# A hybrid layer stack on eight cores: four attention tiles are normed one stage earlier, and four x tiles are loaded ahead of weights

### Which function is being tuned?

```python
x = x + mamba(layernorm(x), ...)          # W_in, conv, scan, W_out
x = x + ffn(layernorm(x), w_gate, w_up, w_down)
x = x + attn(layernorm(x), W)
x = x + ffn(layernorm(x), w_gate, w_up, w_down)

def ffn(x, w_gate, w_up, w_down):         # hidden 3072, int weights * 1/127
    return (silu(x @ wg.T) * (x @ wu.T)) @ wd.T

def attn(x, W):                           # x is the normed input, one head of 1024
    K, V = split(x @ W.T)
    return x + softmax(causal(x @ K.T)) @ V
```

### What was edited?

Attention's tiles 0 to 3 join the ring as a fifth "ln" group of the first FFN: they are loaded from xs2 into xr, normed at hi 2 to 13 of the last chunk's gate and up, and transposed into xnt[1], which serves as the first quarter of attention's transposed input. The groups that stay between the down products are then tiles 4 to 9 instead of 0 to 5, and attention keeps groups 5 to 7. The residual buffers cr0 and cr1 move to the 8 KB that this frees. In the second FFN, three x tiles are loaded before its last 16 gate and up weights, and the fourth before its down weights. The last attention tile's product writes PSUM banks 2 and 3 instead of 4 and 5; it no longer waits for the tile before it to be read out, and the wait for all of attention's output moves from before the second FFN to its second hidden block.

```diff
-    axnt = sb("axnt", F0 + 32768, 16384, BF16)
+    axc = [xnt[1]] + [sb(f"axnt{c}", F0 + 32768 + (c - 1) * 8192, 4096, BF16) for c in (1, 2, 3)]
...
-            if c + 1 < NKF:
+            if c + 1 < NKF + (f == 0):
                 ring += [(f, "ln", c + 1, tt) for tt in range(4)]
             ring += [(f, "res", c, tt) for tt in range(4)]
...
         def load_a(t):
-            if t >= 3:
-                e.wait_ge(a_xn, t - 2)
+            if t >= 7:
+                e.wait_ge(a_xn, t - 6)
...
+        for tt in range(4):
+            load_x(0, "ln", 4, tt)
         for tt in range(3):
             load_x(0, "res", 3, tt)
         e.wait_ge(f_h, 4 * NH)
         for slot, n in stored(0, 2):
             e.wait_ge(d_fst[slot], 16 * n)
-        for t in range(3):
+        for t in range(4, 7):
             load_a(t)
         load_x(0, "res", 3, 3)
-        for t in range(3, 12):
+        for t in range(7, 12):
             load_a(t)
         for slot, n in stored(0, 3):
             e.wait_ge(d_fst[slot], 16 * n)
...
         for q in range(9, NT):
             load_core(q)
+        for tt in range(3):
+            e.wait_ge(d_ast[4 + tt], 16)
+            load_x(1, "ln", 1, tt)
         e.wait_ge(a_sc, NT)
+        for s in range(2):
+            e.wait_ge(d_ast[s], 16 * 2)
         for hi in range(8, NH):
             load_gate_up(1, hi)
         e.wait_ge(a_av, NT)
+        e.wait_ge(d_ast[7], 16)
+        load_x(1, "ln", 1, 3)
         for hi in range(NH):
             load_down(1, hi)
         for s in range(9):
             e.wait_ge(d_ast[s], 16 * (2 if s < 7 else 1))
-        for c in range(NKF):
+        for tt in range(4):
+            load_x(1, "res", 0, tt)
+        for c in range(1, NKF):
             load_chunk(1, c)
...
# TensorE
+            if f == 1 and c == 0 and hi == 1:
+                e.wait_ge(a_x3, NT)
...
                     if f == 0 and c == 3 and tt >= 1:
-                        a_transpose(tt - 1)
+                        a_transpose(tt + 1)
...
-                if 2 * c + 3 < 8:
-                    a_transpose(2 * c + 3)
+                if c < 2:
+                    a_transpose(2 * c + 5)
                 values(c)
-                if 2 * c + 4 < 8:
-                    a_transpose(2 * c + 4)
+                if c == 0:
+                    a_transpose(6)
...
-                    if q >= 1:
+                    if 1 <= q < NT - 1:
                         e.wait_ge(a_x3, q)
                     for half in range(2):
                         for ci in range(q + 1):
-                            i = e.matmul(psb[4 + half], probt[q % 2][:, ci * P:(ci + 1) * P],
+                            i = e.matmul(psb[(2 if q == NT - 1 else 4) + half], probt[q % 2][:, ci * P:(ci + 1) * P],
...
         attention()
-        e.wait_ge(a_x3, NT)
         ffn(1)
...
# VectorE, first FFN
+                    elif f == 0 and c == 3:
+                        if hi in (2, 10):
+                            h_stats(hi // 8)
+                        if hi in (5, 13):
+                            h_norm(hi // 8)
+                        if hi in (8, 16):
+                            f_evac(0, NKF, hi // 8 - 1)
...
                 if f == 0 and c == 3:
-                    a_stats(0)
-                    a_norm(0)
+                    a_stats(2)
+                    a_norm(2)
                     residual(f, c, 0)
-                    a_stats(1)
-                    a_evac(0)
-                    a_norm(1)
-                    residual(f, c, 1)
-                    a_stats(2)
-                    a_evac(1)
-                    a_norm(2)
-                    residual(f, c, 2)
                     a_stats(3)
                     a_evac(2)
                     a_norm(3)
+                    residual(f, c, 1)
+                    a_stats(4)
+                    a_evac(3)
+                    a_norm(4)
+                    residual(f, c, 2)
+                    a_stats(5)
+                    a_evac(4)
+                    a_norm(5)
                     residual(f, c, 3)
```

More of the change, by code:

```diff
@@ L149, in build_nc @@
     axn = [sb(f"axn{i}", F0 + 188416 + i * 2048, 1024, BF16) for i in range(2)]
-    cr = [sb(f"cr{i}", F0 + 147456 + i * 4096, 1024, F32) for i in range(6)] + ar
+    cr = [sb(f"cr{i}", F0 + (57344 if i < 2 else 147456) + i * 4096, 1024, F32)
+          for i in range(6)] + ar
     ps_s = nc.alloc_psum_tensor("ps_s", [P, 2048], F32)
@@ L232, in ln_of, with ln_group @@
     def ln_of(f, c, tt):
-        return tile_of(f, c, tt) - 4
+        return tile_of(f, c, tt) - 4 + 4 * f
+    def ln_group(f, c, gi):
+        return (f * NKF + c) * 2 + gi - 1 + 2 * f
     def gsb(f, c, hi):
@@ L246, in stored @@
         return sorted(out.items())
+    stored_at = [(ring_at[(0, "res", t // 4, t % 4)] % 3, stores[(0, "res", t // 4, t % 4)])
+                 for t in range(NT)]
     def sp_program(e):
@@ L304, in load_x @@
             src = xs1 if f == 0 else xs3
+            if c == NKF:
+                src, t = xs2, tt
+                e.wait_ge(d_fst[stored_at[t][0]], 16 * stored_at[t][1])
             e.dma_start(xr[r % 3][:], src[t * P:(t + 1) * P, :]).then_inc(d_xr[r % 3], 16)
@@ L404, in sp_program @@
             load_core(q)
-        e.wait_ge(a_xn, NT)
+        e.wait_ge(a_xn, NT - 4)
         for q in range(6, 9):
@@ L584, in a_transpose @@
             for t in (2 * g, 2 * g + 1):
-                e.wait_ge(a_xn, t + 1)
-                if t >= 2:
-                    e.wait_ge(a_xnt, t - 1)
+                e.wait_ge(a_xn, t - 3)
+                if t >= 6:
+                    e.wait_ge(a_xnt, t - 5)
                 else:
@@ L605, in ffn @@
                         out_group(25 + 2 * (hi - NB))
-                    if c + 1 < NKF and hi in ((18, 22) if first else (7, 15)):
+                    if c + 1 < NKF + (f == 0) and hi in ((18, 22) if first else (7, 15)):
                         gi = 0 if hi in (18, 7) else 1
@@ L651, in keys @@
         def keys(c):
-            e.wait_ge(a_xnt, 4 * c + 4)
             if c == 0:
                 e.wait_ge(d_wt[0], 16 * 8)
+            else:
+                e.wait_ge(a_xnt, 4 * c)
             for jc in range(ND):
@@ L658, in keys @@
                     i = e.matmul(bank, wt[0][:, dj * 1024 + jc * P:dj * 1024 + (jc + 1) * P],
-                                 axnt[:, dj * 2048 + c * 512:dj * 2048 + (c + 1) * 512],
+                                 axc[c][:, dj * 512:(dj + 1) * 512],
                                  start=(dj == 0), stop=(dj == ND - 1))
@@ L669, in values @@
                 for dj in range(ND):
-                    i = e.matmul(bank, axnt[:, dj * 2048 + tt * P:dj * 2048 + (tt + 1) * P],
+                    i = e.matmul(bank, axc[c][:, dj * 512 + (tt % 4) * P:dj * 512 + (tt % 4 + 1) * P],
                                  wt[1][:, dj * 1024 + half * 512:dj * 1024 + (half + 1) * 512],
@@ L699, in attention @@
                             i = e.matmul(ps_s[:, sbase + n * 512:sbase + n * 512 + cols],
-                                         axnt[:, dj * 2048 + q * P:dj * 2048 + (q + 1) * P],
+                                         axc[q // 4][:, dj * 512 + (q % 4) * P:
+                                                     dj * 512 + (q % 4 + 1) * P],
                                          kt[:, dj * 2048 + n * 512:dj * 2048 + n * 512 + cols],
@@ L832, in f_rstd @@
         def f_rstd(f, c, gi):
-            e.wait_ge(f_mv, (f * NKF + c) * 2 + gi - 1)
+            e.wait_ge(f_mv, ln_group(f, c, gi))
+            if c == NKF:
+                e.activation(aln[:, 2 * gi:2 * gi + 2], blocks(amv[:], 4 * gi + 1, 2, 2, 1), AF.Ln,
+                             bias=eps[:, 0:1])
+                e.drain()
+                e.activation(arstd[:, 2 * gi:2 * gi + 2], aln[:, 2 * gi:2 * gi + 2], AF.Exp,
+                             scale=-0.5).then_inc(f_rs, 1)
+                return
             e.activation(fln[:, 2 * gi:2 * gi + 2], blocks(fmv[:], 4 * gi + 1, 2, 2, 1), AF.Ln,
@@ L840, in a_rstd @@
         def a_rstd(g):
-            e.wait_ge(a_mv, g + 1)
+            e.wait_ge(a_mv, g - 1)
             e.activation(aln[:, 2 * g:2 * g + 2], blocks(amv[:], 4 * g + 1, 2, 2, 1), AF.Ln,
@@ L852, in ffn @@
                     silu_gate(f, c, hi)
-                    if c + 1 < NKF and hi in ((16, 20) if first else (3, 11)):
+                    if c + 1 < NKF + (f == 0) and hi in ((16, 20) if first else (3, 11)):
                         f_rstd(f, c + 1, 0 if hi in (16, 3) else 1)
@@ L856, in ffn @@
                     if f == 0 and c == 3:
-                        a_rstd(tt)
+                        a_rstd(tt + 2)
                     store(f, c, tt)
@@ L861, in attention @@
             for c in range(NKF):
-                if 1 <= c <= 2:
-                    a_rstd(2 * c + 3)
+                if c == 1:
+                    a_rstd(7)
                 for j in range(8):
@@ L869, in attention @@
                            psb[2 + b % 6]).then_inc(a_vev, 1)
```

(60 more changed lines are left out.)

### What did one profiled run look like?

How to read it: one execution, slowest core, us unless ns; L and a number is a source line. 1 busy time by engine, 2 the same in 40 slices (tenths; PEclk the granted TensorE clock), 3 DMA queues, 4 the chain that set the end, 5 groups by cost and what they waited for, 6 DMA issues and landing times.

```text
span 1834.4 us, 23930 instructions; the slowest of 8 cores (1816.5 to 1834.4 us)
## 1 busy us (share of the span) xinstructions
PE 1718.2 (94%) x8344; PEld 779.7 (43%) x8344; DVE 675.5 (37%) x1081; ACT 509.0 (28%) x750; POOL 348.1 (19%) x567
## 2 busy tenths in 40 slices
PE   4788999999999999999999699989879999999999
PEld 2333343444444444444444344445334444444444
DVE  2247766666633132131112553544132231231111
ACT  3467657555522022031011011322121021120110
POOL 5789859662110000000001000000000000000000
PEclk9999999999999999999999899999989999999999
DMA  8757676654457210210205612431920210211101
GB/s 155 122 97 128 116 144 113 160 123 83 127 181 237 87 47 24 92 36 24 80 1 93 183 63 98 151 125 48 314 98 24 92 47 23 79 37 46 46 1 58
DMA packets 57300, 174.33 MB, mean 95 GB/s; under 512 B 7488, under 2 KB 7616, under 8 KB 56416
## 3 DMA queue, kind: packets, MB, share of 16 engines
q1 hardware_dynamic: 39312, 111.31, 19.0%
q0 software_dynamic: 10960, 36.31, 13.8%
q10 hardware_dynamic: 6912, 25.17, 3.4%
HBM read 175.52 MB, written 52.43 MB: 124 GB/s over the span
## 4 chain that ended last, share of the span: by engine, by line
PE 82%; DMA 7%; DVE 3%; issue 2%; ACT 2%; DVEq 1%; SPq 1%; POOL 1%; ACTq 0%; POOLq 0%
PE ps_s L544 34%; PE ps L631 16%; PE ps L516 5%; PE ps_s L439 5%; PE ps L451 4%; PE ps L741 3%; PE ps_s L699 3%; PE ps_s L481 3%; PE ps L670 2%; PE ps L658 2%; DMA ar<-xs 2%; DMA wd<-wd_c 1%; DMA xin<-x 1%; PE ps_s L670 1%; PE ps_s L658 1%
## 5 line engine op out<-in xcount | busy, mean ns | idle before, releaser
L631 PE MATMUL ps<-wd,h 128*128 128x512 bf16 x1536 | 335.0, 380 | 3.6 <-DVE fxnt_b L1042 3.1
L544 PE MATMUL ps_s<-fxnt_b,wgu 128*128 128x512 bf16 x1536 | 332.9, 379 | 0.0
L760 ACT ACTIVATE gs<-ps_s 128x512 f32<-128x512 f32 x180 | 107.5, 597 | 753.6 <-PE ps_s L544 753.5
L976 DVE TENSOR_TENSOR h<-gs,ps_s 128x512 bf16<-128x512 f32 x180 | 123.5, 686 | 452.8 <-ACT gs L760 452.5
L631 PEld LDWEIGHTS ps<-wd,h 128*128 128x128 bf16 x1536 | 150.6, 98 | 186.3 <-issue 6.8
L544 PEld LDWEIGHTS ps_s<-fxnt_b,wgu 128*128 128x128 bf16 x1536 | 150.0, 98 | 180.4 <-issue 0.3
L544 PE MATMUL ps_s<-fxnt_a,wgu 128*128 128x512 bf16 x768 | 170.0, 384 | 18.4 <-DVE h L976 16.3
L1233 POOL TENSOR_SCALAR dg<-ident_s,convw 128x128 bf16<-128x128 bf16 x256 | 180.7, 720 | 14.6 <-DMA mask_s<-mask 14.5
L544 PE MATMUL ps_s<-xnt,wgu 128*128 128x512 bf16 x768 | 171.9, 383 | 3.8 <-DVE h L976 3.8
L1081 DVE SCALAR_TENSOR_TENSOR xr<-ps,xr 128x512 f32<-128x512 f32 x64 | 41.2, 686 | 255.1 <-PE ps L631 255.1
L439 PE MATMUL ps_s<-xnt,win 128*128 128x512 bf16 x512 | 123.1, 384 | 2.1 <-ACT xnt L774 1.2
(11 more groups left out here) (117 smaller groups left out, 1506.1 us busy)
## 6 DMA issues: line engine op xcount, KB each, us to landing
xr<-xs SPq DMA_DIRECT2D x56, 512.0 KB, 3.9
wgu<-wgu_c SPq DMA_DIRECT2D x48, 512.0 KB, 7.4
wgu_c<-wgu_i POOLq DMA_DIRECT2D x24, 512.0 KB, 7.0
wd<-wd_c SPq DMA_DIRECT2D x48, 256.0 KB, 7.3
ar<-xs SPq DMA_DIRECT2D x20, 512.0 KB, 5.3
win<-w_in POOLq DMA_DIRECT2D x32, 256.0 KB, 7.3
xrm<-x SPq DMA_DIRECT2D x32, 256.0 KB, 4.2
xs<-xrm SPq DMA_DIRECT2D x32, 256.0 KB, 4.5
```

Source lines behind the costliest of these rows:

```text
L544: i = e.matmul(psb[2 * (hi % 2) + gu], wgu[f][hi][:, col:col + P], fxnt[f][c % 2][:, dj * 512:(dj + 1) * 512], start=(dj == 0), stop=(dj = ...
L631: i = e.matmul(psb[4 + 2 * (tt % 2) + half], hsb[f][hi][:, tt * P:(tt + 1) * P], wd[hi][:, half * 512:(half + 1) * 512], start=(hi == 0), ...
L760: e.activation(gsb(f, c, hi)[:], psb[2 * (hi % 2)], AF.Silu, scale=1.0 / 127.0).then_inc(f_silu, 1)
L976: e.tensor_mul(hsb[f][hi][:], gsb(f, c, hi)[:], psb[2 * (hi % 2) + 1]).then_inc(f_h, 1)
```

### How fast was the old version?

| what | us |
|---|---|
| median of 3 runs | 1839.57 (1836.72 to 1839.96) |
| the profiled execution | 1835.95 |
| its span on the slowest core, core 5 | 1834.4 |
| spans of the eight cores | 1816.5 to 1834.4 |
| TensorE busy with matmuls | 1718.2 (94% of the span) |
| VectorE busy | 675.5 (37%) |
| ScalarE busy | 509.0 (28%) |

### Faster or slower?

Run time went down by 1.2%.

| | before | after |
|---|---|---|
| median us | 1839.76 (1836.72 to 1840.04) | 1816.90 (1815.35 to 1819.22) |
| spans of the eight cores in the profiled execution | 1816.5 to 1834.4 | 1801.2 to 1816.4 |
| TensorE busy | 1718.2 | 1709.1 |

The ratio is 0.988, with a 95% interval of 0.9863 to 0.9898. The kernel is 22.9 us faster; 1818 had been forecast. Every time given here is the median of the executions in which both halves of the chip ran at their usual clock, because in some executions of any of these kernels the cores of one half show a lower granted clock and take up to 300 us longer. The two busy times of TensorE are no measure of the gain: 164 of the 8344 matmul records are missing from the second trace.

A forecast was written before the change was run, and what follows sets the result against it. TensorE was taken to bound the kernel almost everywhere, so only its idle places could pay. Terms of 16.3 + 1.5 + 1.8 + 2.1 = 21.7 us off 1839.76 gave 1818 us, range 1811 to 1829.

The forecast's parts named there:

- Main cause: Start of second FFN: x tiles queued behind 24 down-weight loads make TensorE stand 16.30 us; loading them earlier removes this wait.
- the slow matmuls behind it: After the gap at the second FFN's start: 48 matmuls take 11.93 us, should take 10.4; another 1.5 us comes back.
- The handover: Attention to second FFN: PSUM read-out waits of 1.77 and 2.10 us go, through other banks and the later wait.
- the sum: Predicted gain at the second FFN's start and the handover: 16.3 + 1.5 + 1.8 + 2.1 = 21.7 us.
- The early norms: First FFN's last down products: norming tiles 0 to 3 earlier only renames groups; same 11.72 us gap, nothing gained.
- The stated danger: Tiles 12 and 13 wanted about 30 us earlier; over 22 us of new waits would bring 1845 us; chance of slower 0.03.
- The reason given for that wait: Last down products: the needed attention load queues behind the last residual tile's, issued only after the first result's store; 11.72 us.

### Why was the prediction right, and where a step of it fell short?

**Main cause, right.** The main cause of the gain is that four x tiles are no longer queued behind the down weights. The forecast put nearly the whole gain at the start of the second FFN: x tiles requested behind 24 down-weight loads came late, VectorE stood in order behind them, and TensorE waited 16.3 us for its products. After the change the first three tiles are requested about 96 us before they are read (1225 and 1321 us), and TensorE's wait is on none of the eight cores, where it had been 11.7 to 16.3 us. The down weights, now behind the fourth tile, were all requested by 1352 us and first needed at 1394. With the x loads put back behind the weights, the old handover and only the early norms kept, the kernel took 1839.73 us, against 1838.65 for the kernel before in the same session. With the x loads put ahead of the weights again it took 1823.78, so the order of four loads in one queue is worth 16.0 us of the 22.9 gained. The stage itself, the gate and up of the second FFN's first chunk, took 104.2 us before on the slowest core (102.2 in the mean of the eight) and 86.3 us on every core, within 0.1, with the x loads early and the old handover: 17.9 us less, where 16.3 for the wait and 1.5 for the slow matmuls behind it had been forecast.

**The handover, right in kind and too small.** At the handover from attention to the second FFN the forecast counted two waits, 1.8 and 2.1 us, until PSUM banks (the buffers of the matmul results) had been read out. With those waits put back the kernel took 1823.78 us instead of 1816.90. The handover stage was 4.2 us longer, near the 3.9 of the waits, but the gate and up behind it was 1.6 us longer too: its first 128 matmuls took 29.47 us with the waits ahead of them and 27.79 us without. The same loss stood in the row of the forecast (80 matmuls in 19.11 us, where the full rate gives 17.4) and was left out of the sum, although it was counted behind the larger wait. With it the sum is 21.7 + 1.7 = 23.4 us; the two stages of the slowest core before became 23.7 us shorter (19.5 + 104.2 against 15.3 + 84.7; in the mean of the eight cores 21.8 us), and the median time 22.9. The slow matmuls behind a wait start 0.43 us apart in the trace, those at the full rate 0.217 (27.79 us for 128). Weight loads of the kernel before, just behind the two waits (start, us, engine):

```profile
1308.51 0.15 PEld L544 LDWEIGHTS ps_s<-fxnt_a,wgu 128*128 128x128 bf16 x1 [0.21 <-issue]
1308.93 0.15 PEld L544 LDWEIGHTS ps_s<-fxnt_a,wgu 128*128 128x128 bf16 x1 [0.28 <-issue]
1309.36 0.15 PEld L544 LDWEIGHTS ps_s<-fxnt_a,wgu 128*128 128x128 bf16 x1 [0.28 <-issue]
```

The granted clock was 0.50 of full speed from 1308.4 to 1311.5 us, just behind the wait of 2.10 us, and 1.00 from 1312 us on: these are the two clock levels of 1.2 and 2.4 GHz. In the changed kernel, which does not wait there, it was 1.00 from 1302 to 1337 us. The Trainium skill, "TensorE: Matmul & The Clock Gate", section "Wait — 56ns, not 53.3ns?", gives 426.7 ns and 215.7 ns from start to start for 512 columns; the trace agrees.

**The early norms, right: nothing gained.** The forecast said that norming four attention tiles in the last gate and up only renames the groups that remain between the down products, with the same wait of 11 us in front of the second of them. With that part alone the ratio to the kernel before was 1.0007 (0.9995 to 1.0018), and without it the changed kernel took 1814.15 us, not more than with it. The wait was 11.7 us on the slowest core before and 11.6 us on the slowest after. The stated danger, that attention tiles 12 and 13, wanted earlier, would hold up VectorE and ScalarE, did not show: keys and values took 116.6 us against 119.1. Its price was off too: new waits of 22 us would only have used up the gain and brought about 1840 us, and the 1845 that went with them takes 27.

**The reason given for that wait was one of two.** The forecast named the order of the queue: the load of the fourth attention tile stands behind a residual load that goes out only when the first result has been stored. The chain of waits of the changed kernel shows this part (start, us, what):

```profile
988.90 14.37 DMA ar<-xs
...
1011.72 10.91 DMA xs<-xr
1022.70 0.32 SPq L316
1023.12 6.04 DMA ar<-xs
```

But with two attention tiles requested ahead of that residual load the wait fell only from 10.8 to 16.0 us on the eight cores to 5.0 to 6.5 us, and the median time by 6.4 us, to 1810.47. The rest was the transfers themselves: 14 loads of attention weights are in flight with the tiles there, and the tile that was waited for took 12.0 us to come. With the second half of those weights started later as well, the wait was gone and the kernel took 1807.67 us. Starting the weights later without the other order shrank the same wait to 2.4 to 4.0 us, since the store that the queue waits for was itself slow under the weights. Yet the time of the one execution was 1817.39 us, no shorter: the weights then delayed the tiles after it, and the wait ahead of the keys' third block rose from 3.1 to 9.3 us. So the two causes overlap: either one taken away removes more than half of the wait, and the time fell in part or not at all. The Trainium skill, "DMA: Bandwidth & Descriptors", section "Issuing engines are not separate DMA queues", states that transfers started by different engines run on the same 16 DMA engines and interleave. The runs agree: with 8 of GpSimd's weight loads held back, ScalarE's store of 512 KB was through in 2.7 to 4.1 us instead of 8.7 to 11.5.

What stays open is what the wait ahead of the keys' third block (8.7 to 11.0 us in the fastest kernel) would be worth; no run took it away.

### What carries over to other kernels?

When a load comes late, look first at what the same queue issued ahead of it and what those requests waited for: moving four 512 KB loads ahead of weight loads gave 16.0 us, and no byte less was moved. Work moved out of a crowded stretch helps only if it is the work that the wait there stands for; count what remains between the waits, in order, before and after. Where a load is both queued late and slow under other transfers, curing one cause may pay in part (6.4 us here, against 9.2 for both) or not at all, as the next wait takes what was gained.

### What did the runs show of the hardware?

A short wait of TensorE can cost more than its length. With waits of 1.77 us and, 7 us later, 2.10 to 2.19 us put back at the handover, the 32 matmuls between them still ran at the full rate (7.07 us), but the 128 matmuls of 512 columns behind the second took 29.47 us instead of 27.79, on all eight cores within 0.1 us. On the slowest core the granted clock there was 0.50 from 1313 to 1315 us and 1.00 from 1317 us on.

A 512 KB store took 8.7 to 11.5 us to land while 14 loads of attention weights were in flight, and 2.7 to 4.1 us with half of the weights held back. The weight loads themselves show the same crowding: with that delay as the only edit their median time to landing fell from 20.1 to 11.3 us. The same loads in the kernel before and in the one with the tile loads moved ahead as well, in the stretch of the down products (kind, count, KB, median us to landing):

```profile
wt<-wt_at POOLq DMA_DIRECT2D x16, 256.0 KB, 17.9
```

```profile
wt<-wt_at POOLq DMA_DIRECT2D x16, 256.0 KB, 12.5
```
